# Skip terms summed by TensorE, and y turned back one tile at a time, in a state-space scan

**Profile.** The page is one execution under the profiler, slowest core; times in us unless marked ns, Lnnn a source line. Parts: engine busy times, 40 slices in busy tenths (PEclk is TensorE's granted clock), DMA queues, the critical chain, the costliest instruction groups (busy, mean ns, idle before and its releaser), DMA issues. The chain is left out here.

```text
span 1806.8 us, 34129 instructions
## 1 busy us (share of the span) xinstructions
PE 1649.4 (91%) x11460; PEld 1379.4 (76%) x11460; DVE 1503.5 (83%) x1239; ACT 1364.0 (75%) x2382; POOL 1319.2 (73%) x601
## 2 busy tenths in 40 slices
PE   7978899999989999999999998999998969998897
PEld 3424888888878888888888887888887847776684
DVE  6575899999999999989999998999997445554367
ACT  3555999999889999989999997999995033332232
POOL 0053899999989999989999998999998002220633
PEclk9968999999999999999999999999998989997999
DMA  8741554444634444444444453444445173000563
GB/s 297 204 7 55 163 147 149 143 145 137 185 119 147 147 139 145 144 153 133 142 146 145 139 170 118 140 145 142 146 147 182 52 214 122 0 1 4 172 204 124
DMA packets 204331, 244.51 MB, mean 135 GB/s; under 512 B 80211, under 2 KB 166447, under 8 KB 203967
## 3 DMA queue, kind: packets, MB, share of 16 engines
q1 hardware_dynamic: 184735, 217.86, 39.4%
q10 hardware_dynamic: 16416, 16.78, 2.8%
q0 software_dynamic: 3072, 8.39, 1.5%
HBM read 199.46 MB, written 42.50 MB: 134 GB/s over the span
## 5 line engine op out<-in xcount | busy, mean ns | idle before, releaser
L937 POOL TENSOR_TENSOR prod<-x,C_all 128x1024 f32<-128x1024 f32 x496 | 1179.6, 2433 | 41.8 <-DVE x L849 40.1
L849 DVE TENSOR_TENSOR_SCAN x<-decay,inp 128x1024 f32<-128x1024 f32 x512 | 1140.3, 2271 | 19.2 <-PE inp L772 9.5
L745 ACT ACTIVATE inT<-duT,B_now 128x256 f32<-128x256 f32 x1536 | 640.0, 496 | 30.2 <-PE inp L772 22.9
L781 PE MATMUL yT<-ident,prod 128*128 128x128 f32 x4096 | 552.9, 278 | 43.8 <-POOL prod L937 6.0
L751 ACT ACTIVATE decay<-delta,rates_now 128x1024 f32<-128x1024 f32 x512 | 558.2, 1137 | 10.3 <-DVE x L849 10.3
L781 PEld LDWEIGHTS yT<-ident,prod 128*128 128x128 f32 x4096 | 451.1, 142 | 105.9 <-POOL prod L937 102.8
L767 PE MATMUL inp<-ident,inT 128*128 128x128 f32 x3072 | 430.9, 277 | 24.9 <-DVE x L849 15.1
L767 PEld LDWEIGHTS inp<-ident,inT 128*128 128x128 f32 x3072 | 344.1, 142 | 62.8 <-DVE x L849 32.6
L772 PE MATMUL inp<-B_diag,duT 128*128 128x128 f32 x2048 | 314.5, 276 | 0.5 <-DMA C_all<-C_dram 0.5
L772 PEld LDWEIGHTS inp<-B_diag,duT 128*128 128x128 f32 x2048 | 270.7, 193 | 0.9 <-DMA C_all<-C_dram 0.9
L1109 POOL TENSOR_TENSOR p<-p,den 128x1232 f32<-128x1232 f32 x16 | 36.0, 2248 | 119.7 <-DVE den L1073 119.7
(11 more groups left out here) (184 smaller groups left out, 1190.7 us busy)
## 6 DMA issues: line engine op xcount, KB each, us to landing
C_all<-C_dram SPq DMA_DIRECT2D x256, 512.0 KB, 3.8
B_diag<-diag_dram SPq DMA_DIRECT2D x256, 128.0 KB, 3.6
diag_dram<-duT ACTq DMA_DIRECT2D x2, 8192.0 KB, 26.0
xs_dram<-zero SPq DMA_DIRECT2D x2, 2944.0 KB, 17.3
eo_dram<-eo SPq DMA_DIRECT2D x46, 128.0 KB, 2.5
xs<-xs_dram SPq DMA_DIRECT2D x22, 256.0 KB, 3.5
sz_dram<-sz SPq DMA_DIRECT2D x8, 512.0 KB, 2.6
sz_q<-sz_dram SPq DMA_DIRECT2D x4, 1024.0 KB, 7.2
```

What stands on the lines that cost most here:

```text
L745: last = nc.scalar.activation(inT[n % N_T][:, c, :], chunks(quarter)[:, c, :], ACT.Identity, scale=B_now[s][:, c, col:col + 1])
L781: last = nc.tensor.matmul(yT[:, c, k * P:(k + 1) * P], prod[i % N_PROD][:, c * P:(c + 1) * P], mem["ident"][:], start=False, stop=False, i ...
L849: nc.vector.tensor_tensor_scan(state[i % N_STATE][:], decay[i % N_DECAY][:], inp[i % N_IN][:], 0.0, ALU.mult, ALU.add).then_inc(scan_done, 1)
L937: nc.gpsimd.tensor_tensor(prod[i % N_PROD][:], state[i % N_STATE][:], C_all[n % N_C][:], ALU.mult).then_inc(prod_done, 1)
```

**Old kernel.**

- time, median of 3 runs: 1806.49 us (1803.44 to 1807.25)
- the profiled execution: its own time, its span: 1808.56 us, 1806.8 us
- busy: PE, VectorE, ScalarE, GpSimd: 1649.4, 1503.5, 1364.0, 1319.2 us
- GpSimd multiply (L937), 496 tiles: 1179.6 us, 2433 ns each
- VectorE scan (L849), 512 tiles: 1140.3 us, 2271 ns each
- PE adding up into `yT` (L781), 4096 matmuls: 552.9 us, 278 ns each
- skip terms on VectorE (L874), 8: 1280 ns each (median)
- gates on VectorE (L882), 8: 1218 ns each (median)
- copies of `yT` (L864), 8 halves: 1220 ns each (median)
- zero matmuls (L788), 32: 376 ns each (median)

**Computes.**

```python
def step(h, inputs):
    d_t, B_t, C_t, u_t = inputs
    dA = jnp.exp(d_t[:, :, None] * A)
    h = h * dA + (d_t * u_t)[:, :, None] * B_t[:, None, :]
    y_t = jnp.einsum('bdn,bn->bd', h, C_t)
    return (h, y_t)
...
y = jnp.transpose(ys, (1, 0, 2)) + u * D     # D: the skip weights, one per channel
y = y * jax.nn.silu(z)                       # the gate
out = y @ W_out
return residual + out
```

**Change tried.** The skip weights are put on diagonals (`skip_diag`) by VectorE at the start. PE adds the skip terms into `yT` as one matmul after each of 16 tiles of a quarter's first turn. The zero matmuls go: the first transposed sum of each PSUM bank carries `start`, the last one `stop`. The copy of `yT` comes after the scan of tile 2 and not of tile 1. The two y tiles are turned back one at a time, before tiles 8 and 10, each into the buffer whose scan has just ended, while tiles 8 and 9 swap buffers. VectorE reads the turned y from PSUM and multiplies it by the gate in one instruction.

```diff
+        def bank(at, i):
+            flipped = at.opens and BACK <= i < BACK + QM
+            return inp[(i + flipped) % N_IN]
...
+            sp.dma_start(skip[:], io["skip"]).then_inc(ld_late, 16)
             for quarter in range(QUARTERS):
...
             def transposes(at, i):
...
-                pe.wait_ge(scan_done, at.tiles + i - N_IN + 1 + SCAN_FREE)
+                if at.opens and i in (BACK + 1, BACK + QM + 1):
+                    pe.wait_ge(y_gated, (at.quarter - 1) * QM + (i - BACK) // QM + 1)
+                elif at.opens and i in (BACK, BACK + QM):
+                    pe.wait_ge(scan_done, at.tiles + i + SCAN_FREE)
+                else:
+                    pe.wait_ge(scan_done, at.tiles + i - N_IN + 1 + SCAN_FREE)
...
-            def add_up(at, i):
+            def add_up(at, i, start=False, stop=False):
...
-                                            start=False, stop=False, is_transpose=True)
+                                            start=start and c % 2 == 0, stop=stop and c % 2 == 1, is_transpose=True)
...
-            def bound(start):
-
-                for j in range(BB // 2):
-                    last = nc.tensor.matmul(yT[:, 2 * j:2 * j + 2, :].rearrange("p c d -> p (c d)"), zeros[:], zeros[:, 0:1].broadcast_to([1, HALF]),
-                                            start=start, stop=not start)
-                return last
...
-            def back(quarter):
-
-                pe.wait_ge(yT_taken, Y_HALVES * (quarter + 1))
-                for k in range(QM):
-                    for c in range(BB):
-                        last = nc.tensor.transpose(inp[k % N_IN][:, c * P:(c + 1) * P], chunks(quarter)[:, c, k * P:(k + 1) * P], mem["ident"][:])
-                    last.then_inc(y_back, 1)
+            def add_skip(quarter, part):
+
+                c, k = divmod(part, QM)
+                b, half = divmod(quarter, QD)
+                m = half * QM + k
+                nc.tensor.matmul(yT[:, c, k * P:(k + 1) * P], mem["u"][:, b, m, c * P:(c + 1) * P], skip_diag[:, m, :], start=False, stop=False)
+
+            def back(quarter, k):
+
+                for c in range(BB):
+                    last = nc.tensor.transpose(inp[k % N_IN][:, c * P:(c + 1) * P], chunks(quarter)[:, c, k * P:(k + 1) * P], mem["ident"][:])
+                last.then_inc(y_back, 1)
...
             def turn_of(at, first=False, last=False):
...
-                        if first and at.quarter and i + AHEAD == BACK:
-                            pe.wait_ge(scan_done, at.tiles + BACK + SCAN_FREE)
-                            back(at.quarter - 1)
-                        if first and at.quarter and 0 <= i + AHEAD - BACK < QM:
-                            pe.wait_ge(y_skip, (at.quarter - 1) * QM + i + AHEAD - BACK + 1)
+                        for k in range(QM):
+                            if first and at.quarter and i + AHEAD == BACK + k * QM:
+                                if k == 0:
+                                    pe.wait_ge(yT_taken, Y_HALVES * at.quarter)
+                                pe.wait_ge(scan_done, at.tiles + BACK + k * QM - 1 + SCAN_FREE)
+                                back(at.quarter - 1, k)
                         transposes(at, i + AHEAD)
...
-                        bound(True)
-                    add_up(at, i)
-                if last:
-                    bound(False).then_inc(yT_full, 1)
+                    add_up(at, i, start=first and i == 0, stop=last and i == TILES - 1)
+                    if first and SKIP_AT <= i < SKIP_AT + QM * BB:
+                        if i == SKIP_AT and at.quarter == 0:
+                            pe.wait_ge(skip_set, 1)
+                        add_skip(at.quarter, i - SKIP_AT)
...
             def take(quarter):
 
-                dve.wait_ge(yT_full, quarter + 1)
+                dve.wait_ge(summed, (quarter + 1) * NS * QM + SUM_FREE)
...
-            def skipped(quarter):
...
-                    nc.vector.scalar_tensor_tensor(out=rows, in0=rows, scalar=skip[:, m:m + 1], in1=inp[k % N_IN][:], op0=ALU.mult, op1=ALU.add).then_inc(y_skip, 1)
...
-                dve.wait_ge(y_skip, quarter * QM + k + 1)
-                nc.vector.tensor_tensor(rows, rows, sz[:, k, :], ALU.mult).then_inc(y_gated, 1)
+                dve.wait_ge(y_back, quarter * QM + k + 1)
+                nc.vector.tensor_tensor(rows, inp[k % N_IN][:], sz[:, k, :], ALU.mult).then_inc(y_gated, 1)
...
-                    if first and at.quarter and i == BACK:
-                        skipped(at.quarter - 1)
+                    if first and at.quarter and i in (BACK, BACK + QM):
+                        gated(at.quarter - 1, (i - BACK) // QM)
                     scan(at, i)
...
-                    if first and at.quarter and i == 1:
+                    if first and at.quarter and i == 2:
                         take(at.quarter - 1)
-                    if first and at.quarter and BACK < i <= BACK + QM:
-                        gated(at.quarter - 1, i - BACK - 1)
```

More of the change, by code:

```diff
@@ L606, in stage_scan @@
     BACK = 8
+    SKIP_AT = 12
     Y_HALVES = 2
@@ L618, in stage_scan @@
         skip = sb("skip", [P, MB])
-        zeros = sb("zeros", [1, P], BF16)
+        skip_diag = sb("skip_diag", [P, MB, P])
         w_out = sb("w_out", [P, MB, D])
@@ L640, in stage_scan @@
         row_in = [sem(f"row_in{i}") for i in range(N_C)]
-        zeros_set, warmed = sem("zeros_set"), sem("warmed_exp")
+        skip_set, warmed = sem("skip_set"), sem("warmed_exp")
         cols_in = sem("cols_in")
@@ L648, in stage_scan @@
         summed = sem("summed")
-        yT_full, yT_taken, y_back = sem("yT_full"), sem("yT_taken"), sem("y_back")
+        yT_taken, y_back = sem("yT_taken"), sem("y_back")
         projected, added = sem("projected"), sem("added")
         stats_done, mean_done = sem("stats1_done"), sem("mean1_done")
-        y_skip, y_gated = sem("y_skip"), sem("y_gated")
+        y_gated = sem("y_gated")
         class Turn:
@@ L659, in __init__ @@
                 self.turns = quarter * TURNS + turn
+                self.opens = isinstance(turn, int) and turn == 0 and quarter > 0
                 self.ends = isinstance(turn, int) and turn == TURNS - 1
@@ L715, in _ @@
                 if quarter == 0:
-                    sp.dma_start(skip[:], io["skip"]).then_inc(ld_late, 16)
                     sp.dma_start(mem["cx"][:], io["ctx_1024"].rearrange("b j d -> j b d")).then_inc(ld_late, 16)
@@ L730, in _ @@
                 sp.dma_start(mem[to], io[name].rearrange("(k p) n -> p k n", p=P)).then_inc(ld_attention, 16)
+            sp.wait_ge(ld_late, 16 * 3)
             sp.wait_ge(ld_attention, 16 * 3)
@@ L757, in _ @@
             pe.sem_inc(summed, SUM_FREE)
-            pe.wait_ge(zeros_set, 1)
             def transposes(at, i):
@@ L764, in transposes @@
                     pe.wait_ge(inT_act, at.steps + n + 1)
-                pe.wait_ge(scan_done, at.tiles + i - N_IN + 1 + SCAN_FREE)
+                if at.opens and i in (BACK + 1, BACK + QM + 1):
[4 more added lines that the diff above has]
+                    pe.wait_ge(scan_done, at.tiles + i - N_IN + 1 + SCAN_FREE)
                 for c in range(ACT_CH):
-                    nc.tensor.transpose(inp[i % N_IN][:, c * P:(c + 1) * P], inT[n % N_T][:, c, k * P:(k + 1) * P], mem["ident"][:])
+                    nc.tensor.transpose(bank(at, i)[:, c * P:(c + 1) * P], inT[n % N_T][:, c, k * P:(k + 1) * P], mem["ident"][:])
                 if k == 0:
@@ L771, in transposes @@
                 for c in range(ACT_CH, BB):
-                    last = nc.tensor.matmul(inp[i % N_IN][:, c * P:(c + 1) * P], chunks(quarter)[:, c, k * P:(k + 1) * P], B_diag[n % N_C][:, c - ACT_CH, :],
+                    last = nc.tensor.matmul(bank(at, i)[:, c * P:(c + 1) * P], chunks(quarter)[:, c, k * P:(k + 1) * P], B_diag[n % N_C][:, c - ACT_CH, :],
                                             start=True, stop=True)
                 last.then_inc(in_full, 1)
-            def add_up(at, i):
+            def add_up(at, i, start=False, stop=False):
                 product(pe, at, i)
@@ L826, in _ @@
             pe.wait_ge(scan_done, QUARTERS * NS * QM + SCAN_FREE)
-            back(QUARTERS - 1)
+            pe.wait_ge(yT_taken, Y_HALVES * QUARTERS)
+            for k in range(QM):
+                back(QUARTERS - 1, k)
             for pair in range(TB // 2):
                 if pair < 2 * N_IN:
-                    pe.wait_ge(y_skip, (QUARTERS - 1) * QM + pair // 2 + 1)
+                    pe.wait_ge(y_gated, (QUARTERS - 1) * QM + pair // 2 + 1)
                 for s in range(2):
@@ L842, in _ @@
             dve.sem_inc(prod_dve, DVE_PROD_FREE)
-            nc.vector.memset(zeros[:], 0.0).then_inc(zeros_set, 1)
             def scan(at, i):
@@ L848, in scan @@
                 product(dve, at, i - N_STATE)
-                nc.vector.tensor_tensor_scan(state[i % N_STATE][:], decay[i % N_DECAY][:], inp[i % N_IN][:], 0.0, ALU.mult, ALU.add).then_inc(scan_done, 1)
```

(10 more changed lines are left out.)

**Estimate beforehand.** GpSimd bounds the scan, but VectorE's late scans starve it at the hand-overs; 16.5 us there plus 1.9 at the end less 1 charged gives 17.4 us won, so 1789 us, range 1782 to 1797.

**Effect.** New time over old: 0.990, so faster.

The changed kernel took 1787.28 us (median of 4 runs, 1786.04 to 1788.43) beside 1804.97 us for the kernel before: 17.7 us less, a ratio of 0.990 with a 95% interval of 0.9881 to 0.9919. Its profiled execution spans 1786.0 us.

A forecast was written before the change was run, and what follows sets the result against it.

The forecast's parts named there:

- the sum forecast: Whole kernel: 16.5 us at the hand-overs plus 1.9 at the end, less 1 charged, gives 17.4 us won.
- 18.4 were forecast: Hand-overs and end together: 16.5 us and 1.9 us of gain, before the 1 us charge.
- 5.5 us a hand-over, 16.5 in all: Three hand-overs between quarters: VectorE's removed waits and skip terms win 5.9 us each, less 0.4 given back.
- the two new waits: Each hand-over: 0.4 us given back for short waits between the flipped PSUM buffers.
- The 1.64 us for a slow tile stays: Hand-over: VectorE's 1.64 us wait for a slowly built tile remains, as PE idles during the copy.
- GpSimd's idle time, 22 us, is the ceiling: Three hand-overs: GpSimd loses about 7.3 us at each, 22 us in all, the most the change can win there.
- The gates stay: Hand-over: VectorE's gate multiplies remain, with no gain counted for them.
- The end gains 1.9 us: Kernel's end: closing zero matmuls, 1.88 us on the path to the output projection, go, winning 1.9 us.
- A skip matmul is 0.13 us, against 0.33 us that PE idles per tile: PE, 16 added skip matmuls per quarter: 0.13 us each should nearly fit into its 0.33 us idle per tile.
- the 1 us charged for the matmuls and the earlier skip load: Whole kernel: 1 us in all set against the gain for PE's added skip matmuls and the earlier skip load.
- The clock may stay at half for 25 us: Copy to second gate: half clock loses 12.5 us of PE work three times, about 1826 us; slower had chance 0.04.

**Why the prediction was right.**

1789 us (1782 to 1797) was forecast and 1787.28 measured; the sum forecast was 17.4 us, the medians differ by 17.7. The mechanism was the one forecast, but that the two numbers are so close is partly luck: single executions of one kernel spread over 10 us and more, and the two profiled executions show 21.7 us won at the hand-overs and the end, where 18.4 were forecast.

**The main cause** is VectorE's time at the three hand-overs. From tile 1's scan to VectorE's own multiply at tile 17 it took 147.8 us in the three before and 128.0 after, 19.8 us less. That shortens the kernel, since GpSimd, which bounds the rest of a quarter, waits for VectorE's scans there. By the rows, the skip terms went (7.5 us), the wait for the copy went (6.4), waits for the turned y and the tile behind it fell from 5.4 to 2.2, waits for a tile that PE built slowly went (2.2), and the gates got 0.7 us shorter: 20.0 us. The runs bear out the parts. With the skip terms put back on VectorE alone the hand-overs took 8.4 us more (5.2 of it at full clock) and the kernel 1793.66 us. With the copy one tile earlier they took 3.8 us more, with the zero matmuls back 5.9, with both y tiles turned back together 5.2; of these three figures 0.8 to 3.0 us are falls of PE's clock, which come at some hand-overs and not at others.

Step by step:

- "5.5 us a hand-over, 16.5 in all" was the forecast gain: the trace gives 6.1, 6.3 and 7.4 us. The terms taken away, VectorE's wait for the copy (2.16 us) and the skip terms (2.47), were right; the two new waits cost 0.72 us and not 0.4. The clock fell at all three hand-overs of the profiled execution before and at none after. By VectorE's waits, an estimate, that is about 3 of the 19.8 us (0.4, 0.9 and 1.8); the other 17 or so are what the change itself won, beside the 16.5 forecast.
- "The 1.64 us for a slow tile stays", because PE idles during the copy and may come back at a low clock: the wait was gone in the profiled execution. In a second execution of the changed kernel a wait of 1.70 us came back in one of three hand-overs, at about the size that was forecast: there PE idled 2.30 us while y was copied, and from 490 to 493 us its clock was 0.50. But with the same idle time it stayed at 1.00 in the five other hand-overs, so the idle time alone doesn't bring the fall.
- "GpSimd's idle time, 22 us, is the ceiling": its idle time at the hand-overs fell by 13.6 us only (22.7 to 9.1), while 19.8 us were won. Another 5.8 us came out of its busy time (1179.6 to 1173.8 us). Beside the old gates, which read two operands from SBUF, a multiply showed up to 3.36 us in place of 2.35. So a busy time in the profile can hold waiting, and a ceiling read from idle time alone was too low, though the gain stayed under it.
- "The gates stay": they did, at 1.20 us each, but the forecast missed that it hangs on their operand in PSUM. In a kernel that reads both operands from SBUF at the new place (it leaves out the turned y and multiplies u itself), a gate took up to 4.25 us and the three hand-overs 9.0 us more, 1.7 of it a fallen clock; at three of the six gates it was GpSimd's multiply that stretched instead, to 3.38 us. The Trainium skill's page "SBUF — State Buffer" (Who interferes with whom) says that a VectorE instruction with two SBUF inputs contends with a GpSimd instruction that reads SBUF, and one with at most one SBUF input, outside what it calls the 2-port perf modes, doesn't; these traces agree, with a gate of 4.21 us in the first case against 1.20 in the second.
- "The end gains 1.9 us": from the last multiply to the output projection it was 9.8 us before and 7.9 after.
- "A skip matmul is 0.13 us, against 0.33 us that PE idles per tile": mis-sized. An fp32 product shows as two records: the 64 skip matmuls stand as 128, and a pair takes 0.30 us of weight loads, as PE's rows in the changed kernel show (below). It still fits, just: nine scans took 19.71 us beside the first skip matmuls and 19.70 us in the kernel without. Of the 1 us charged for the matmuls and the earlier skip load, the traces show one wait of 0.2 us of GpSimd in the first quarter; the load's part can't be told, as the first scan began at 186.79 us after and 185.80 before, and between 181.4 and 188.4 over all profiled executions.

```profile
1112.05 0.91 PEld L793 LDWEIGHTS yT<-ident,prod 128*128 128x128 f32 x8
1112.93 0.30 PEld L802 LDWEIGHTS yT<-skip_diag,u 128*128 128x128 f32 x2
```

- "The clock may stay at half for 25 us": it didn't. It read 1.00 over the hand-overs of the profiled execution, and in the second execution it was at half for some 3 us of one.

What stays open is when exactly the clock falls: the runs show that it does at some hand-overs and what it costs, not what decides it, nor whether zero matmuls make it likelier (it fell in 5 of 6 hand-overs with them and in 8 of 18 without).

**What to carry to other kernels.**

Where two engines bound a kernel by turns, measure the stretch between two events that every variant has; here it showed effects of 1 us where single executions of one kernel spread over 10 us. Work moved from the engine that sets the pace to one with a gap per tile was all but free here because it fitted the gap; to tell whether it will, remember that a count of records isn't a count of matmuls. A VectorE operation that ran beside GpSimd was cheaper with an operand in PSUM (1.20 us against up to 4.25), with the same arithmetic.

**What was not expected of the hardware.**

A VectorE multiply of two SBUF operands and GpSimd's multiply of two SBUF operands excluded each other, and either could be the one that waits. With the gate reading SBUF at its new place, VectorE's took 4.25 and 4.21 us at two of six gates (about 1.2 alone): by the timelines it waited behind two multiplies of GpSimd in a row, not behind the running one alone. At one it took 3.37 us, behind one multiply, and at the other three 1.42 to 1.76 us, with GpSimd's next multiply stretched to 3.36 or 3.38 us (2.35 alone). In the kernel before it was GpSimd's, too, that took up to 3.36 us. In all these cases the profile counts the wait as busy time. What decides who waits stays open.

PE's granted clock fell at some hand-overs and not at others, in the same kernel on the same work: 1.00, 1.00, 1.00 in one execution and 0.91, 1.00, 1.00 over 20 us in another, the 0.91 being 3 us at the lower level (0.50, 1.2 GHz) among the rest at 1.00. PE had idled 2.3 us ahead of it in each, while y was copied.
